# Two-layer decoder on eight cores: cross attention summed over projected values, two heads per sum bank

## What was changed

The values of a pair of heads are projected first, by pieces: `value(pair, part)` makes four key tiles of 128 columns (two heads of 64) with three matmuls each, `last(k)` makes the short 13th tile for four or two pairs, and `flips` turns the weights of Wv. ScalarE writes the high part of each piece and VectorE the remainder, beside a column of ones per head. Cross attention multiplies each exponential tile by 65, 64 and (the remainder) 65 columns, both heads of a pair share a sum bank, and division, turn and output run once per pair, with 128 rows and Wo itself. Three folds are gone. Two pieces run after the context attention, nine and the second part of `flips` among the experts, one (`last(0)`) behind them, and ten in the rounds of cross attention, in bank `MISC`. Filler matmuls (`warm`) around the pieces are fewer, and several buffers share memory in another way.

```diff
-KEYS_IN_EXPERTS = [0, 2, 4, 8, 10, 13]
-FOLDS_IN_EXPERTS = [6, 12]
+V_TILES = [range(0, 4), range(4, 8), range(8, 12)]
+FIRST_FOUR, LAST_TWO = (0, 1, 2, 3), (4, 5)
+IN_EXPERTS = {0: ("keys", 9), 2: ("keys", 10), 4: ("keys", 11), 6: ("keys", 12), 8: ("keys", 13), 9: ("value", 0, 2), 10: ("keys", 14),
+              11: ("value", 1, 0), 12: ("flips", 1), 13: ("value", 1, 1), 14: ("value", 1, 2), 16: ("value", 2, 0), 19: ("value", 2, 1), 22: ("value", 2, 2)}
+IN_CROSS = {(1, 1): ("value", 3, 0), (1, 3): ("value", 3, 1), (3, 1): ("value", 3, 2), (3, 3): ("value", 4, 0), (5, 1): ("value", 4, 1),
+            (5, 3): ("value", 4, 2), (7, 1): ("last", 1), (7, 3): ("value", 5, 0), (9, 1): ("value", 5, 1), (9, 3): ("value", 5, 2)}
...
@@ TensorE @@
+            def piece(o, kt, k_, pair, first):
+                keys_, heads = slice(kt * P, kt * P + k_), slice(pair * P, (pair + 1) * P)
+                mm(o, c_h[0:DC + 1, keys_], wv_h[:, heads], start=first, stop=False, skip_group_check=True)
+                mm(o, c_h[0:DC + 1, keys_], wv_l[:, heads], start=False, stop=False, skip_group_check=True)
+                return mm(o, c_l[:, keys_], wv_h[0:DC, heads], start=False, stop=True, skip_group_check=True)
+            def value(pair, part, b=SIDE):
+                job = ("value", pair, part)
+                pe.wait_ge(side_used, ALL_JOBS.index(job))
...
+                for j, kt in enumerate(V_TILES[part]):
+                    m = piece(bank(b, P, j * P, P), kt, P, pair, j == 0)
+                m.then_inc(side_ready, 1)
+            def last(k, b=SIDE):
+                pe.wait_ge(side_used, ALL_JOBS.index(("last", k)))
+                for j, pair in enumerate((FIRST_FOUR, LAST_TWO)[k]):
+                    m = piece(bank(b, LASTK, j * P, P), NK - 1, LASTK, pair, j == 0)
+                m.then_inc(side_ready, 1)
...
@@ context_attention, its end @@
-                warm(4, 7)
-                keys(NPAIR + 2)
-                warm(5, 7)
+                warm(1, 7)
+                value(0, 0)
+                keys(NPAIR + 1)
+                warm(2, 7)
+                value(0, 1)
+                warm(2, 7)
@@ experts, in its loop @@
-                    if c in KEYS_IN_EXPERTS:
-                        keys(10 + KEYS_IN_EXPERTS.index(c))
-                    elif c in FOLDS_IN_EXPERTS:
-                        fold(1 + FOLDS_IN_EXPERTS.index(c))
+                    if c in IN_EXPERTS:
+                        if c == 16:
+                            pe.wait_ge(xw_made, 1)
+                        job(*IN_EXPERTS[c])
@@ experts, its end @@
-                keys(16)
+                keys(15)
                 pe.wait_ge(down_copied, 1)
...
-                warm(5, 7)
-                keys(17)
-                warm(3, 7)
+                warm(2, 7)
+                last(0)
+                warm(1, 7)
+                keys(16)
+                warm(2, 7)
@@ cross_values @@
-                if p == 0 and h >= 2:
-                    pe.wait_ge(xsum_read, h - 1)
+                pair, e = divmod(h, 2)
+                if p == 0 and e == 0:
+                    pe.wait_ge(value_ones, len(vals))
+                    pe.wait_ge(side_used, ALL_JOBS.index(("value", pair, 2)) + 1)
+                    pe.wait_ge(side_used, ALL_JOBS.index(("last", 0 if pair in FIRST_FOUR else 1)) + 1)
+                    if pair >= 2:
+                        pe.wait_ge(xsum_read, pair - 1)
                 for j, (kt, k_) in enumerate(CROSS_TILES[p]):
+                    high, low = vals[pair][0:k_, kt, e, 0:XD + 1], vals[pair][0:k_, kt, e, XD + 1:]
                     for t in range(QT):
-                        o, q0 = bank(SUM_BANK[h % 2], P, t * 2 * (DC + 1), 2 * (DC + 1)), j * SEQ + t * P
-                        mm(o, xp_high(n, k_, q0, P), c_tok[0:k_, kt, :, :].rearrange("p a c -> p (a c)"),
-                           start=(p == 0 and j == 0 and t == 0), stop=False, skip_group_check=True)
-                        m = mm(o[:, 0:DC + 1], xp_l[0:k_, n % 3, q0:q0 + P], c_tok[0:k_, kt, 0, :], start=False,
-                               stop=(p == NPAIR - 1 and j == 1), skip_group_check=True)
+                        o, q0 = bank(SUM_BANK[pair % 2], P, (2 * t + e) * (XD + 1), XD + 1), j * SEQ + t * P
+                        mm(o, xp_high(n, k_, q0, P), high, start=(e == 0 and p == 0 and j == 0 and t == 0), stop=False, skip_group_check=True)
+                        mm(o[:, 0:XD], xp_high(n, k_, q0, P), low, start=False, stop=False, skip_group_check=True)
+                        m = mm(o, xp_l[0:k_, n % 3, q0:q0 + P], high, start=False, stop=(p == NPAIR - 1 and j == 1), skip_group_check=True)
@@ cross_output @@
-                    m = mm(bank(MISC, P, t * P, P), xo[:, cols(t)], g_mat[:, h, :], start=(t == 0), stop=True, skip_group_check=True)
+                    m = mm(bank(MISC, P, t * P, P), xo[:, cols(t)], wo_pairs[:, pair, :], start=(t == 0), stop=True, skip_group_check=True)
@@ cross_attention, in its loop @@
+                        if (h, p) in IN_CROSS:
+                            kind, *of = IN_CROSS[h, p]
+                            (value if kind == "value" else last)(*of, b=MISC)
-                        if p == 3 and h > 0:
-                            sums_turned(h - 1)
-                        if p == 4 and h > 0:
-                            cross_output(h - 1)
+                        if p == 3 and h > 0 and h % 2 == 0:
+                            sums_turned(h // 2 - 1)
+                        if p == 4 and h > 0 and h % 2 == 0:
+                            cross_output(h // 2 - 1)
@@ ScalarE @@
+            def value(pair, part, b=SIDE):
+                act.wait_ge(side_ready, ALL_JOBS.index(("value", pair, part)) + 1)
+                kt, n = V_TILES[part][0], len(V_TILES[part])
+                fn(vals[pair][:, kt:kt + n, :, 0:XD], bank(b, P, 0, n * P).rearrange("p (n e c) -> p n e c", n=n, e=2), ACT.Copy, scale=1.0 / UP).then_inc(piece_hi, 1)
-            def averages_hi(h):
-                act.wait_ge(xden_done, h + 1)
-                if h:
-                    act.wait_ge(xsum_read, h)
-                for t in range(QT):
-                    m = fn(oqh[:, t, :], bank(SUM_BANK[h % 2], P, t * 2 * (DC + 1), DC + 1), ACT.Copy, scale=xr[:, h % 2, t:t + 1])
@@ VectorE @@
+            def value_low(pair, part, b=SIDE):
+                dve.wait_ge(piece_hi, PIECES.index(("value", pair, part)) + 1)
...
+                stt(v_[:, :, :, XD + 1:], bank(b, P, 0, n * P).rearrange("p (n e c) -> p n e c", n=n, e=2), 1.0 / UP, v_[:, :, :, 0:XD], ALU.mult, ALU.subtract).then_inc(side_used, 1)
+            def averages(pair):
...
+                tt(oq[:], sums_of(pair)[:, :, :, 0:XD], over(xr[:], XD), ALU.mult).then_inc(xsum_read, 1)
```

More of the change, by code:

```diff
@@ L199, in decoder @@
         c_l = sb("c_l", [DC, CTX], F16)
-        c_tok = sb("c_tok", [P, NK, 2, DC + 1], F16)
-        xs = [split(lt["x"], D)] + [sb(f"xs{n}", [P, QT, D])[:] for n in range(1, 6)]
-        ys = sb("ys", [P, QT, D])
+        tokens_home = sb("tokens_home", [P, NK * VW])
+        c_tok = tokens_home[:].bitcast(F16)[:, 0:NK * 2 * (DC + 1)].rearrange("p (n a c) -> p n a c", n=NK, a=2)
+        xs = [split(lt["x"], D)] + [sb(f"xs{n}", [P, QT, D])[:] for n in range(1, 4)]
+        xs += xs[1:3]
+        ys = xs[3]
         xt = sb("xt", [P, 1 + SEQ])
@@ L228, in decoder @@
         tok = sb("tok", [P, QT, 3, D])
+        rows, bias = raw_tok[:].rearrange("p a n -> p (a n)")[0:1, 0:nr], tok[:].rearrange("p t a n -> p (t a n)")[0:1, :]
+        rw = views(rows, ROWS)
+        bias_h, bias_l = (pr[:].rearrange("p a n -> p (a n)").bitcast(F16)[0:1, k * 6 * D:(k + 1) * 6 * D] for k in range(2))
         tok1 = sb("tok1", [P, QT, 2, D])
@@ L252, in decoder @@
         places = [w[:].rearrange("p a n -> p (a n)").bitcast(F16)[:, k * CTX:(k + 1) * CTX] for w in (wg32, wu32, wd) for k in range(2)]
-        key_a, key_b = places[0:NA], [w[0:XE, :] for w in places[NA:NA + NB]]
-        stage = [rope[:, 0:CHUNKS[0][1]], qk[:].rearrange("p a n -> p (a n)")[:, 0:CHUNKS[0][1]]]
+        key_a, key_b = places[0:NA], [w[0:XE, :] for w in places[NA:4] + [sel_bits[:].bitcast(F16)[:, 0:CTX]]]
+        value_homes = [sb("values0", [P, NK * VW])[:], tokens_home[:], home[:, 0:NK * VW], home[:, NK * VW:], wd[:].rearrange("p a n -> p (a n)")[:, 0:NK * VW],
+                       sb("values5", [P, NK * VW])[:]]
+        vals = [place.bitcast(F16).rearrange("p (n e c) -> p n e c", n=NK, e=2) for place in value_homes]
+        stage = [rope, qk[:].rearrange("p a n -> p (a n)")]
         scaled = prod[:].rearrange("p a b n -> p (a b n)").bitcast(F16)[:, 0:XH * XD]
@@ L507, in _ @@
             sp.dma_start(sel_bits[0:2 * NE, :], d["sel"]).then_inc(wd_in, 16)
+            for e in range(2):
+                sp.dma_start(wo_pairs[half_of(e), :, :], d["pack3"][:, PACK3["x1wv"]:].rearrange("p (j e n) -> p j e n", e=2, n=D)[:, :, e, :]).then_inc(wo_in, 16)
+            sp.wait_ge(tok_lo, 1)
```

(85 more changed lines are left out.)

250 lines of the change are left out of this document (148 added, 102 removed).

## The computation

```python
x = ln(x + L0_attn(x))            # causal, 16 heads of 8, rotary
x = ln(x + L0_xattn(x, ctx))      # one head of 128 over the context
x = ln(x + L0_ffn(x))             # 32 experts (top 8) and a shared one
x = ln(x + L1_attn(x))            # causal, 16 heads, relative positions
x = ln(x + L1_xattn(x, ctx))      # 12 heads of 64, below
x = ln(x + L1_ffn(x))             # 8 small experts

def L1_xattn(query, cross, mask): # what the change is about
    q = (query @ Wq.T + bq).reshape(b, 256, 12, 64)
    k = (cross @ Wk.T + bk).reshape(b, 1601, 12, 64)
    v = (cross @ Wv.T + bv).reshape(b, 1601, 12, 64)
    attn = softmax(where(mask, -inf, q @ k / sqrt(64)))
    return (attn @ v).reshape(b, 256, 768) @ Wo.T + bo
```

## Where the time went without the edit

| | before |
|---|---|
| median of 3 runs | 268.68 us (268.07 to 270.01) |
| time of the profiled execution | 268.63 us |
| span in the profile (slowest core) | 266.8 us, cores 263.8 to 266.8 |
| TensorE matmuls busy | 241.9 us (91%), 2150 instructions |
| VectorE busy | 189.1 us (71%) |
| ScalarE busy | 148.1 us (55%) |
| GpSimd busy | 135.9 us (51%) |
| chain that ended last | PE 60%, DVE 23%, POOL 5%, ACT 4%, DMA 3% |

### One profiled run, no edit

One profiled execution on the slowest core, in us unless ns is written; L12 is line 12 of the kernel. 1 busy time (PEld: TensorE's weight loads), 2 busy tenths in 40 slices (PEclk: granted clock), 3 DMA queues, 4 the chain that ended last, 5 costly groups with the idle time before them and its releaser, 6 DMA issues.

```text
span 266.8 us, 5604 instructions; the slowest of 8 cores (263.8 to 266.8 us)
## 1 busy us (share of the span) xinstructions
PE 241.9 (91%) x2150; PEld 168.7 (63%) x2150; DVE 189.1 (71%) x446; ACT 148.1 (55%) x333; POOL 135.9 (51%) x165
## 2 busy tenths in 40 slices
PE   7787999997899999999898999999999999999990
PEld 3434554764667755445543787888887978888640
DVE  2889859935975564878959878668768677766444
ACT  1464845754758545266446557567666675566410
POOL 6056025993379652267321666575666657563111
PEclk9998569999979999999999999999999999999997
DMA  5999800000000001800000033213312330330000
GB/s 148 237 253 330 276 16 0 4 0 1 2 0 0 2 1 33 187 2 2 0 2 0 10 86 92 58 39 92 95 41 55 92 95 19 77 64 0 2 0 21
DMA packets 6984, 16.24 MB, mean 61 GB/s; under 512 B 2502, under 2 KB 3527, under 8 KB 6510
## 3 DMA queue, kind: packets, MB, share of 16 engines
q1 hardware_dynamic: 6958, 15.89, 23.6%
HBM read 8.36 MB, written 0.13 MB: 32 GB/s over the span
## 4 chain that ended last, share of the span: by engine, by line
PE 60%; DVE 23%; POOL 5%; ACT 4%; DMA 3%; issue 3%; SPq 1%; POOLq 0%; DVEq 0%; ACTq 0%
PE ps L1021 8%; PE ps L537 7%; PE ps L1006 5%; PE ps L1007 5%; PE ps L978 5%; DVE xmax L1914 4%; PE ps L1023 4%; DMA ct<-in_mask 3%; PE ps L901 2%; DVE pr_l L1646 2%; PE ps L1038 2%; POOL pr_l L1415 2%; DVE raw_tok L1905 2%; POOL keys_l L1415 2%; DVE pr_l L1977 2%
## 5 line engine op out<-in xcount | busy, mean ns | idle before, releaser
L1415 POOL TENSOR_TENSOR pr_l<-home 128x512 f16<-128x512 f32 (+1 forms) x66 | 63.5, 969 | 47.8 <-ACT home L1348 46.7
L1348 ACT ACTIVATE home<-ps 128x512 f32<-128x512 f32 (+1 forms) x84 | 47.5, 566 | 30.6 <-PE ps L1007 28.9
L1914 DVE TENSOR_REDUCE xmax<-ps 128x1 f32<-128x512 f32 x72 | 48.0, 684 | 11.8 <-PE ps L978 10.6
L1021 PE MATMUL ps<-c_tok,home 128*128 128x194 f16 (+1 forms) x312 | 49.7, 247 | 1.4 <-DVE pr_l L1977 1.2
L1023 PE MATMUL ps<-c_tok,pr_l 128*128 128x97 f16 (+1 forms) x312 | 46.1, 205 | 0.0
L1006 PE MATMUL ps<-home,wg 128*128 128x256 f16 (+1 forms) x156 | 39.1, 274 | 0.0
L537 PE MATMUL ps<-quiet 128*128 128x512 bf16 x123 | 35.8, 411 | 1.3 <-POOL quiet L1417 1.3
L1021 PEld LDWEIGHTS ps<-c_tok,home 128*128 128x128 bf16 (+1 forms) x312 | 30.3, 97 | 3.2 <-DVE pr_l L1977 1.9
L1023 PEld LDWEIGHTS ps<-c_tok,pr_l 128*128 128x128 f16 (+1 forms) x312 | 30.3, 97 | 1.1
L1007 PE MATMUL ps<-raw_tok,wu 66*128 66x256 f16 (+1 forms) x104 | 26.0, 273 | 0.0
L537 PEld LDWEIGHTS ps<-quiet 128*128 128x128 bf16 x123 | 12.4, 106 | 10.1 <-issue 1.7
(11 more groups left out here) (326 smaller groups left out, 573.4 us busy)
## 6 DMA issues: line engine op xcount, KB each, us to landing
wg<-keys_h SPq DMA_DIRECT2D x6, 200.1 KB, 2.7
wg<-keys_l SPq DMA_DIRECT2D x6, 200.1 KB, 3.8
wg<-in_wg SPq DMA_DIRECT2D x1, 1088.0 KB, 15.2
wu<-in_wu SPq DMA_DIRECT2D x1, 1088.0 KB, 17.1
wd<-in_wd SPq DMA_DIRECT2D x1, 1088.0 KB, 19.4
wu<-keys_h SPq DMA_DIRECT2D x5, 200.1 KB, 4.1
wg<-ct SPq DMA_DIRECT2D x4, 200.1 KB, 3.0
home<-in_pack SPq DMA_DIRECT2D x1, 768.0 KB, 11.5
```

Source lines behind the costliest of these rows:

```text
L1021: mm(o, xp_high(n, k_, q0, P), c_tok[0:k_, kt, :, :].rearrange("p a c -> p (a c)"), start=(p == 0 and j == 0 and t == 0), stop=False, skip ...
L1348: fn(xp[0:k_, n % 3, 0:w], bank(CROSS_BANK[n % 3], k_, 0, w), ACT.Exp, scale=XD ** -0.5).then_inc(xexp_done, 1)
L1415: sub = lambda to, a, b: g_.tensor_tensor(to, a, b, ALU.subtract)
L1914: red(xmax[:, q // 3, q % 3:q % 3 + 1], bank(b, P, 0, PARTS[q % 3][1]), AX.X, ALU.max).then_inc(xmax_read, 1)
```

## Forecast, written ahead of the run

The prediction took TensorE's order of work to set cross attention's pace (busy 105.3 of 109 us). From 268.7 us it took 9 saved there and added 2 for the experts, giving 261.5 us, range 256.5 to 267.0.

## Measured

Change in run time: +3.5%.

The change made the kernel slower: 278.31 us (median of 4 runs, 277.28 to 280.64) beside 269.28 us for the kernel before on the same chip; ratio 1.0352, 95% interval 1.027 to 1.0434. A ratio here is not the quotient of the medians beside it: it leaves out runs in which one die of the chip ran slow, and the medians count them.

What follows compares the result with a forecast made beforehand.

Steps and rivals of the forecast that it cites:

- it costs about 2 us net: Expert stage: nine more pieces (6 us) for two folds of 1.1 us, partly replacing idle time and filler; about 2 us net.
- The strongest way to the slow side: Shorter loop waits, cross attention stays at 109 us, experts grow 4 us: 273 us; slower by over 1% had chance 0.08.
- saves 9 us: Cross attention: 11 to 12 us of TensorE work go, 2 to 3 us are lost, so it saves 9 us.
- 0.027 us by the column: Cross attention: each replacement matmul of 65 or 64 columns takes 0.027 us, with its weight load hidden.
- the 312 groups: Cross attention: three short matmuls take 0.085 us instead of 0.13, saving 0.045 each; 312 of them save 14 us.
- The ten pieces: Cross attention: nine projection pieces of 0.66 us each and a smaller tenth add 6.3 us of TensorE work.
- 2 to 3 us for them: Cross attention: 2 to 3 us lost to score tiles passing ScalarE and GpSimd within two shorter turns, and maxima.
- the maxima: Cross attention: the maxima wait for VectorE, part of the 2 to 3 us expected to be lost.
- GpSimd's remainders: Cross attention: the slow-side case has the shorter loop waiting for exponentials and these, keeping the stage at 109 us.
- the forecast's 4 us for fewer outputs and turns: Cross attention: output matmuls and the turn run for six pairs instead of twelve heads, saving some 4 us.
- The forecast's last sum: Whole kernel: 268.7 us before, minus 9 for cross attention, plus 2 for the experts, given as 261.5 us.

## Review

### Why the prediction was wrong

Forecast: 261.5 us, faster. Measured: 278.3 us, 3.5% slower. Most of what the forecast said of cross attention happened, at a smaller size; the step that failed is the stage ahead. By stages (median of eight cores) the experts with their norm took 12.6 us more, context attention 2.0 us more and cross attention 5.9 us less, which is 8.7 of the 9.0 us.

**The failed step: "it costs about 2 us net" for the expert stage.** The forecast counted the added value pieces (small jobs that project four key tiles for two heads, each 12 matmuls) as 6 us of TensorE work, less the folds that go, partly hidden in idle time and filler. The expert stage grew by 12.6 us (35.3 to 47.9), though it got seven such pieces and a short one and not the nine that were counted; the other two run after the context attention, whose 2.0 us the forecast put at nothing. The matmuls were the smaller part: with all pieces ahead of cross attention (the early pieces) multiplied on TensorE and everything that ScalarE and VectorE do for them left out, the expert stage took 39.7 us. What was not counted is the rest of a piece: a copy by ScalarE (0.65 us), a remainder by VectorE (0.68 us), and one bank for all side jobs, which passes from TensorE to ScalarE to VectorE and back. Every engine works in order, so each stands still where its part of a job comes up before the others have done theirs. This is the main cause of the result: the pieces ahead of cross attention cost the expert stage about 11.8 us, 3.6 us by their matmuls and 8.2 us by ScalarE's and VectorE's shares and the waits (39.7 to 47.9).

**How the 12.6 us divide.** With the folds gone and the weight turns come, and neither pieces nor moved query weights, the stage took 1.1 us less than before (34.2 for 35.3). The query weights, made two and three chunks earlier on ScalarE and in the middle of the stage rather than behind it on VectorE, cost about 1.9 us, a move the forecast did not price at all. That figure is read from the traces of two kernels without early pieces, one with the query weights moved and one with them in their old place: where they are made, a chunk of experts takes 3.9 us in the first and 2.0 us in the second. (The whole stage was 3.5 us longer in the first, 37.7 for 34.2 us, but the rest is a lower clock. It followed a wait that a stand-in constant, set on GpSimd just ahead of the stage, had caused.) The matmuls of the pieces cost the 3.6 us left of 5.5 (34.2 to 39.7), and the rest of the pieces 8.2 us. Of these 8.2 us, 2.8 went when a single job changed places with the next, so that TensorE no longer stood 2.6 us for remainders that VectorE makes behind the layer norm and ScalarE's copies behind a long step, and kept its clock; 2.1 went when ScalarE's copy released the bank and not VectorE's remainder. Some 3.3 us remain (if the two add up, which was not tried together); the trace shows the experts' product waiting 0.44, 0.61 and 0.66 us for VectorE's weighing there, but no run took that part away alone.

**"The strongest way to the slow side" was the wrong one.** It let cross attention stay at 109 us for want of exponentials and added 4 us for the experts, giving 273 us. Cross attention fell, and the experts alone passed that price three times over.

**Cross attention "saves 9 us": it saved 5.9.** Right were the direction and most of the mechanism: TensorE set the pace, and short matmuls with a weight load each ran close together. One term was off. The time of one short matmul was taken as 0.027 us by the column, and it is 0.031: twelve of them run from 200.44 to 200.81 in the timeline after.

```profile
200.44 0.19 PE L1087 MATMUL ps<-home,pr 128*128 128x65 f16 x1
200.47 0.19 PE L1088 MATMUL ps<-home,pr 128*128 128x64 f16 x1
200.50 0.19 PE L1089 MATMUL ps<-home,pr_l 128*128 128x65 f16 x1
...
200.81 0.69 PE L1105 MATMUL ps<-wo_pairs,xo 128*128 128x128 f32 x4
```

Four groups of two took 0.51 us before and four groups of three now take 0.37, so the 312 groups (one for each key tile, query half and head) save 10.9 us and not 14: these 3.1 us are what is missing from the 9. The 291 columns in 0.127 us of the kernel before already gave 0.028 for 65. The Trainium skill, "TensorE: Matmul & The Clock Gate", section "Wait — 56ns, not 53.3ns?", states a fixed cost of about 2.5 ns for each matmul at the full clock; by that a 65-column one is estimated at 29.6 ns, nearer the measured 31 than my 27. The ten pieces took 0.69 us each (205.60 to 206.29 in the same timeline) and about 6.5 us together, as forecast. The waits grew by 2.2 us, and the forecast had put 2 to 3 us for them. It named the maxima, and there it was: once in every two heads TensorE stood 0.76 us for them where it had stood 0.43 us. It also named GpSimd's remainders, and near the end two waits of 0.38 and 0.36 us stand behind them. The kernel after:

```profile
181.20 0.39 PE L1038 MATMUL ps<-wu,raw_tok 66*128 66x512 f16 x1 [0.76 <-DVE xmax L2047]
...
198.86 0.39 PE L1038 MATMUL ps<-sel_bits,raw_tok 66*128 66x512 f16 x1 [0.76 <-DVE xmax L2047]
...
257.56 0.20 PE L1087 MATMUL ps<-values,pr 128*128 128x65 f16 x1 [0.38 <-POOL pr_l L1506]
```

and the kernel before:

```profile
183.90 0.39 PE L978 MATMUL ps<-wd,raw_tok 66*128 66x512 f16 x1 [0.43 <-DVE xmax L1914]
...
202.16 0.39 PE L978 MATMUL ps<-wu,raw_tok 66*128 66x512 f16 x1 [0.43 <-DVE xmax L1914]
```

TensorE's idle time over the whole stage went from 4.3 to 6.5 us (core 1). Start to start of the two rows is 17.66 us for two heads and two pieces after, and 18.26 us before. With 10.9 us for the short matmuls, the forecast's 4 us for fewer outputs and turns, 6.5 us for the pieces and 2.2 us for the waits, the sum is 6.2 us, against 5.9 measured; the 4 us were not measured by themselves, but TensorE's busy time fell by 8.2 us, near the 8.4 that the terms without the waits give.

The forecast's last sum is also off by itself: 268.7 - 9 + 2 is 261.7, and 261.5 was written.

**What the change is worth without the loss.** With the early pieces left out on every engine, the query weights in their old place and the new cross attention with its ten pieces kept, the kernel took 266.3 us, ratio 0.985 (0.977 to 0.993). That leaves work out and is a bound, not a version: even so it is not the forecast 261.5 us. Part of the gap is the clock. On two of the eight cores cross attention began at a mean granted clock of 0.78 (over 23 us) and took 118.6 us in place of 113.9, and the slowest core is the time: its span was 264.7 us, and the longest of the six other cores 259.9 us.

### What to carry to other kernels

Price a side job by its whole trip, not by the matmuls that it adds: who reads the bank, where that reader stands in its own in-order program, and when the next job needs the bank again. A piece with 0.7 us of matmuls held its bank for 2.3 to 3.5 us; of the 11.8 us that the pieces cost the expert stage, the matmuls account for about 3.6. The Trainium skill, "Perfetto Trace Analysis", section "Matmuls", advises to rotate independent matmul groups through different banks so that one group's reading overlaps the next group's matmuls; here one bank served all side jobs, and giving it up after ScalarE's copy took 2.1 us off the stage, while a second bank was not tried. Look at where a small job stands relative to a layer norm: two neighbours in the wrong order cost 2.8 us. And when an experiment leaves work out, compare the granted clock of each stage before subtracting: one stand-in constant, set at a bad place, added 1.9 us to a stage that it had nothing to do with.

### What the runs showed of the hardware

- VectorE and GpSimd: two VectorE steps of a layer norm (128x128 float32, from and to memory) took 0.60 us as a pair where GpSimd was idle, 1.22 us where a GpSimd subtraction of 0.93 us ran at their side, and 3.85 us where that subtraction and then a 2.88 us memset did; they ended with the memset. The Trainium skill, "SBUF — State Buffer", section "Terms", says that the two engines share a pair of memory ports as an exclusive lock, held for the full instruction; the trace agrees. An experiment that puts a long set on GpSimd can so be slower by its whole length, and in this kernel the subtraction beside the context attention's norm costs 0.6 us already.
- TensorE: matmuls of 65 and 64 columns, each with a weight load of 128x128, ran every 31 ns, so loads of that size were hidden even there.
- The granted clock after a wait: TensorE stood idle for 4.26 us ahead of the expert stage in the kernel with that memset, and the stage began at 1.2 GHz (mean 0.84 over 17.00 us). With the constant set at the start of the kernel it stood 1.43 us at the same point, and the same 91 matmuls took 15.09 us at 1.00.
- The granted clock by core: in the three kernels without the early pieces, or with their matmuls alone, two or three of eight cores ran the start of cross attention partly at 1.2 GHz, which cost them 3 to 4.7 us; most of the others, with the same program, did not. What sets one core apart from another there was not found.
